# Layer 1 experts by sorted rows: units of one expert each, with outputs gathered back

## The edit

A row's rank of each expert, which `gates` computes, is kept. A new stage `dispatch` counts, for each half of the rows (25 and 24 blocks), the rows of each expert, and gives each pair of row and expert a place in a list sorted by expert, in which each expert begins at a multiple of 256. It makes the list of row numbers by matmuls of one-hot tiles (`hoth`, 128 x 50 x 60 for the tile of a place, and `hotl`, 128 x 50 x 128 for the row in it, in each half), and a list of each unit's expert. There are always 30 units of 256 places in the first half and 29 in the second, which is enough for any routing.

`experts` then does, for each of 59 units: gather its 256 rows from DRAM by two indirect DMAs of GpSimd, fetch its expert's first two weight matrices from DRAM, transpose the rows on TensorE, compute layers 1 and 2 with plain float32 matmuls and layer 3 with the three float32r passes as before, add the bias, and store the outputs to DRAM (`t_ys`). The outputs are gathered back, two rows for each row, by two indirect DMAs a block, and added to X with their gates. The blocks 0 to 20 are gathered back between the units from number 38 on; the others after the last unit's gather, those of the second half when all units are stored. `turn_and_route` stores rows in place of transposed rows, and only the third weights are loaded and split ahead.

```diff
+def dispatch(nc, prefix, GT, rank, ex, tri, gr, slot, gsel, ids, eid):
...
+        UH = HB + ex - 1
+        TILES = 2 * UH
...
+            for s in range(2):
+                n = BLOCKS[s]
+                pool.wait_ge(hoth_ready, s + 1)
+                nc.gpsimd.tensor_tensor(
+                    byb[s][:, 0:2 * n, :].rearrange("p (n c) t -> p n (c t)", c=2),
...
+                nc.scalar.activation(byp[:, 0:2 * n, :], hoth[:, 0:2 * n, :], ACT.Copy,
+                                     scale=pid[:, 0:1]).then_inc(byp_ready, 1)
...
+                n = 2 * BLOCKS[s]
+                for k in range(n):
+                    nc.tensor.matmul(psI[s][:, :], hotl[s][:, k, :], byp[:, k, :], start=k == 0, stop=False)
+                    last = nc.tensor.matmul(psI[s][:, :], hotl[s][:, k, :], byb[s][:, k, :],
+                                            start=False, stop=k == n - 1)
...
+            mark_tiles(0)
+            mark_rows(0)
+            mark_tiles(1)
+            mark_rows(1)
...
 def experts
...
+        UH = HB + EX1 - 1
+        UNITS = 2 * UH - 1
+        R = 8
+        Y = 4
+        LATE = 4
+        HELD = (3, 4)
...
+        FIRST = UH + R
+        def steps(stages):
+            for u in range(UNITS + LATE):
+                for lag, stage in stages:
+                    if 0 <= u - lag < UNITS:
+                        stage(u - lag)
+        def chosen(eng, u):
+            return at(eng.value_load(eid[0:1, u:u + 1], min_val=0, max_val=EX1 - 1))
+        @block.gpsimd
+            def take(u):
+                wait(pool, turned, u - R + 1)
+                for q in range(2):
+                    pool.indirect_dma_start(
+                        out=rows[u % R][:, q, :], out_offset=None, in_=t_row,
...
+            def take_back(b):
+                if b == 0:
+                    for s in range(2):
+                        pool.wait_ge(y_stored[s], 16 * ((UH + 1 - s) // 2))
+                if b == HB:
+                    for s in range(2):
+                        pool.wait_ge(y_stored[s], 16 * ((UNITS + 1 - s) // 2))
+                wait(pool, added, 2 * (b - Y + 1))
+                for c in range(2):
+                    pool.indirect_dma_start(
+                        out=back[b % Y][:, c, :], out_offset=None, in_=t_ys[b // HB],
...
+            for u in range(UNITS):
+                if u >= FIRST:
+                    take_back(u - FIRST)
+                take(u)
+            for b in range(UNITS - FIRST, BLOCKS):
+                take_back(b)
+        @block.tensor
+            def turn(u):
+                pe.wait_ge(landed[u % R], 32 * (u // R + 1))
+                wait(pe, hT_ready, u - 1)
+                for q in range(2):
+                    for k in range(KD):
+                        last = nc.tensor.transpose(psT[u % 2][:, k, q * P:(q + 1) * P],
+                                                   rows[u % R][:, q, k * P:(k + 1) * P], ident[:, :])
+            def hidden(l):
+                def stage(u):
+                    pe.wait_ge(held_in[l][u % HELD[l]], 16 * (u // HELD[l] + 1))
+                    pe.wait_ge((hT_ready, mid_ready)[l], (u + 1) * (1, KD)[l])
+                    wait(pe, (mid_ready, full_ready)[l], u * KD)
                     for j in range(KD):
                         for k in range(KD):
-                            for a, b in PASSES:
...
+                            last = nc.tensor.matmul(psH[l][j][:, 0:W], held[l][u % HELD[l]][:, k, j * P:(j + 1) * P],
+                                                    x[:, k, :], start=k == 0, stop=k == KD - 1)
+            def rows_of(u):
+                e = chosen(pe, u)
+                pe.wait_ge(hid_ready, u + 1)
+                wait(pe, y_ready, u - 1)
+                for q in range(2):
                     for k in range(KD):
                         for a, b in PASSES:
+                            of = w3[a][:, e, k, :].rearrange("p a c -> p (a c)")
...
+            steps(((LATE, rows_of), (-1, turn), (2, hidden(1)), (0, hidden(0))))
+        @block.scalar
...
+            steps(((-1, turn), (2, take(1)), (0, take(0))))
+        @block.vector
...
+            steps(((LATE, take_rows), (2, low), (0, add_early)))
+            for b in range(UNITS - FIRST, BLOCKS):
+                add(b)
+        @block.sync
...
+            def hold(l):
+                def stage(u):
+                    e = chosen(sp, u)
+                    wait(sp, made[l], (u - HELD[l] + 1) * KD)
+                    k = u % HELD[l]
+                    sp.dma_start(held[l][k][:, :, :].rearrange("p k c -> p (k c)"),
+                                 (w1_in, w2_in)[l][:, e, :, :].rearrange("p a k c -> p (a k c)")).then_inc(held_in[l][k], 16)
...
+            steps(((-2, hold(0)), (0, hold(1)), (LATE, store), (0, give_early)))
...
 def gnn_ffn
...
-                whole = [r.sb(f"whole{l}", [P, EX1, KD, D]) for l in range(3)]
+                whole = r.sb("whole", [P, EX1, KD, D])
...
+            gates(nc, "gate1", S, GT, EX1, tri, rank)
+            dispatch(nc, "disp1", GT, rank, EX1, tri, gr, slot, gsel, ids, eid)
+            experts(nc, "ex1", X, t_row, t_ys, slot, gsel, ids, eid, ident, e1_w1, e1_w2, w3, [b1, b2], b3, out)
```

More of the change, by code:

```diff
@@ L1771, in _, with columns, mark_tiles, mark_rows @@
             nc.scalar.activation(t1[:, :], t0[:, :], ACT.Sqrt).then_inc(std_ready, 1)
-def experts(nc, prefix, X, t_hT, GT, weights, biases, out_bias, out_dram):
+def dispatch(nc, prefix, GT, rank, ex, tri, gr, slot, gsel, ids, eid):
+    with ExitStack() as stack:
+        m = Mem(nc, stack, prefix)
+        BLOCKS = (HB, VB + 1 - HB)
+        PAD = 16
+        UH = HB + ex - 1
+        TILES = 2 * UH
+        ones = m.sb("ones", [P, P], BF16)
+        under = m.sb("under", [P, P], BF16)
+        mask = m.sb("mask", [P, NB, ex], BF16)
+        run = [m.sb(f"run{k}", [P, 2, PAD + HB, ex]) for k in range(2)]
+        steps_of = m.sb("steps_of", [P, HB])
+        block_of = m.sb("block_of", [P, NB])
+        pid = m.sb("pid", [P, 1])
+        over = m.sb("over", [P, 2, ex, HB])
+        units = m.sb("units", [P, 2, ex])
+        lower = m.sb("lower", [P, 2, ex, ex])
+        base = m.sb("base", [P, 2, ex])
+        start = m.sb("start", [P, 2, ex])
+        place = m.sb("place", [P, 2, HB, ex])
+        mine = m.sb("mine", [P, 2, NB, ex])
+        relf = m.sb("relf", [P, NB, 2])
+        reli = m.sb("reli", [P, NB, 2], I32)
+        loi = m.sb("loi", [P, NB, 2], I32)
+        hii = m.sb("hii", [P, NB, 2], I32)
+        lo = m.sb("lo", [P, NB, 2])
+        hi = m.sb("hi", [P, NB, 2])
+        past = m.sb("past", [P, 2, UH, ex])
+        eidf = m.sb("eidf", [P, 2, UH])
+        hotl = [m.sb(f"hotl{s}", [P, HB * 2, P], BF16) for s in range(2)]
+        hoth = m.sb("hoth", [P, HB * 2, TILES], BF16)
+        byp = m.sb("byp", [P, HB * 2, TILES], BF16)
+        byb = [m.sb(f"byb{s}", [P, HB * 2, TILES], BF16) for s in range(2)]
+        psP = m.ps("psP", [P, NB * ex])
+        psN = m.ps("psN", [P, NB * ex])
+        psI = [m.ps(f"psI{s}", [P, TILES]) for s in range(2)]
+        consts_ready = m.sem("consts_ready")
+        mask_ready = m.sem("mask_ready")
+        counted = m.sem("counted")
+        step = m.sem("step")
+        hotl_ready = m.sem("hotl_ready")
+        hoth_ready = m.sem("hoth_ready")
+        byp_ready = m.sem("byp_ready")
+        byb_ready = m.sem("byb_ready")
+        placed = m.sem("placed")
+        block = stack.enter_context(nc.Block())
+        def columns(t, s):
+            return t[:, s * HB:s * HB + BLOCKS[s], :].rearrange("p n c -> p (n c)").unsqueeze(2)
+        @block.gpsimd
+        def _(pool):
+            for k in range(2):
+                nc.gpsimd.memset(run[k][:, :, 0:PAD, :], 0.0).then_inc(consts_ready, 1)
+            nc.gpsimd.tensor_scalar(steps_of[:, :], gr.iota[:, 0:HB], float(W), None,
+                                    ALU.mult).then_inc(consts_ready, 1)
+            nc.gpsimd.tensor_scalar(block_of[:, :], gr.iota[:, 0:NB], float(P), None,
+                                    ALU.mult).then_inc(consts_ready, 1)
+            nc.gpsimd.tensor_scalar(pid[:, :], gr.diff[:, 0:1], -1.0, None, ALU.mult).then_inc(consts_ready, 1)
+            pool.wait_ge(consts_ready, 5)
+            for s in range(2):
[3 more added lines that the diff above has]
+                    byb[s][:, 0:2 * n, :].rearrange("p (n c) t -> p n (c t)", c=2),
+                    hoth[:, 0:2 * n, :].rearrange("p (n c) t -> p n (c t)", c=2),
+                    block_of[:, s * HB:s * HB + n].unsqueeze(2).to_broadcast([P, n, 2 * TILES]),
+                    ALU.mult).then_inc(byb_ready, 1)
+        @block.scalar
+        def _(act):
+            act.wait_ge(consts_ready, 5)
+            for s in range(2):
+                n = BLOCKS[s]
+                act.wait_ge(hoth_ready, s + 1)
+                wait(act, placed, s)
+                nc.scalar.activation(byp[:, 0:2 * n, :], hoth[:, 0:2 * n, :], ACT.Copy,
```

(206 more changed lines are left out.)

93 lines of the change are left out of this document (32 added, 61 removed).

## The program it belongs to

```python
rh = jax.nn.relu(features @ router_w1 + router_b1)
expert_logits = jax.nn.softmax(rh @ router_w2 + router_b2, axis=-1)
top_w, top_i = jax.lax.top_k(expert_logits, TOP_K)
routing_weights = jax.nn.softmax(top_w, axis=-1)
h1 = jax.nn.relu(jnp.einsum('bsd,edh->bseh', features, expert_w1) + expert_b1)
h2 = jax.nn.relu(jnp.einsum('bseh,ehf->bsef', h1, expert_w2) + expert_b2)
expert_out = jnp.einsum('bsef,efo->bseo', h2, expert_w3) + expert_b3
sel = jnp.take_along_axis(expert_out, top_i[:, :, :, None], axis=2)
combined = jnp.sum(sel * routing_weights[..., None], axis=2)
...
x = x + _L1_ffn_ref(_layernorm(x, axis=-1)[None], ...)[0]
```

## Where the time went without the edit

| | |
|---|---|
| Time before, median of 3 runs | 5312.07 us (5307.72 to 5318.83) |
| Profiled execution, its own time | 5320.13 us |
| Its span in the trace | 5317.1 us |
| Instructions | 80,808 |
| TensorE matmul busy | 4029.2 us, 76% |
| VectorE busy | 3346.5 us, 63% |
| GpSimd busy | 2812.3 us, 53% |
| ScalarE busy | 2069.9 us, 39% |
| Mean granted TensorE clock | 0.891 of full speed |
| HBM read, written | 271.62 MB, 56.53 MB |

### Its profile

The page is one execution under the profiler, slowest core; times in us unless marked ns, Lnnn a source line. Parts: engine busy times, 40 slices in busy tenths (PEclk is TensorE's granted clock), DMA queues, the critical chain, the costliest instruction groups (busy, mean ns, idle before and its releaser), DMA issues. The chain is left out here.

```text
span 5317.1 us, 80808 instructions
## 1 busy us (share of the span) xinstructions
PE 4029.2 (76%) x25396; PEld 3563.7 (67%) x25396; DVE 3346.5 (63%) x6579; ACT 2069.9 (39%) x3333; POOL 2812.3 (53%) x2722
## 2 busy tenths in 40 slices
PE   3666565554999999999999991565655666489999
PEld 3444444434999999999999991444444444378888
DVE  6777777765777777777777778622222223656666
ACT  2000000003777777777777771200000000455555
POOL 1777777754766666666666660277777774000000
PEclk8888888875999999999999996788888888799999
DMA  3222222212121211222222215233333332200000
GB/s 108 55 55 56 55 55 55 55 40 102 37 45 43 43 42 41 45 43 43 43 41 45 43 41 201 90 103 104 103 103 105 104 104 60 92 21 24 16 24 15
DMA packets 185372, 331.82 MB, mean 62 GB/s; under 512 B 58610, under 2 KB 101084, under 8 KB 181148
## 3 DMA queue, kind: packets, MB, share of 16 engines
q0 software_dynamic: 99328, 177.64, 15.2%
q1 hardware_dynamic: 82188, 144.16, 8.0%
q10 hardware_dynamic: 3600, 6.56, 0.4%
HBM read 271.62 MB, written 56.53 MB: 62 GB/s over the span
## 5 line engine op out<-in xcount | busy, mean ns | idle before, releaser
L1435 POOL DMA_INDIRECT rgraph_rows<-t_src,rgraph_stage x1024 | 1188.6, 1161 | 691.8 <-DVE rgraph_val L1509 385.0
L1522 DVE TENSOR_TENSOR rgraph_wide<-rgraph_hoth,rgraph_part 128x680 fp32r<-128x680 f32 x1024 | 832.0, 865 | 377.5 <-PE rgraph_sums L1653 350.5
L518 POOL DMA_INDIRECT gin_rows<-t_row,gin_stage x832 | 786.8, 946 | 487.8 <-issue 266.1
L1653 PE MATMUL rgraph_sums<-rgraph_wide,rgraph_hot 128*128 128x340 f32 x6144 | 1024.6, 322 | 18.1 <-DVE rgraph_wide L1522 13.4
L1653 PEld LDWEIGHTS rgraph_sums<-rgraph_wide,rgraph_hot 128*128 128x128 f32 x6144 | 959.2, 189 | 31.1 <-issue 21.5
L518 POOL DMA_INDIRECT att_rows<-t_msg,att_stage x832 | 785.3, 944 | 269.2 <-issue 266.4
L658 PE MATMUL att_psW<-att_val,att_hot 128*128 128x260 f32 x1664 | 541.9, 496 | 444.8 <-DVE att_val L584 280.7
L658 PE MATMUL gin_psW<-gin_rows,gin_hot 128*128 128x256 f32 x1664 | 539.5, 495 | 437.6 <-DMA gin_rows<-t_row,gin_stage 248.7
L658 PEld LDWEIGHTS att_psW<-att_val,att_hot 128*128 128x128 f32 x1664 | 412.5, 254 | 574.0 <-issue 485.3
L658 PEld LDWEIGHTS gin_psW<-gin_rows,gin_hot 128*128 128x128 f32 x1664 | 416.3, 256 | 560.7 <-issue 477.5
L1564 ACT ACTIVATE rgraph_hot<-rgraph_iota,rout_lo 128x384 fp32r<-128x384 f32 x1024 | 546.2, 604 | 295.4 <-PE rgraph_sums L1653 282.3
(11 more groups left out here) (277 smaller groups left out, 5970.0 us busy)
## 6 DMA issues: line engine op xcount, KB each, us to landing
rgraph_lob<-t_lo SPq DMA_DIRECT2D x128, 256.0 KB, 3.3
t_y<-rgraph_y SPq DMA_DIRECT2D x100, 256.0 KB, 2.4
addex_y<-t_y SPq DMA_DIRECT2D x25, 1024.0 KB, 4.9
rgraph_rows<-t_src,rgraph_stage POOLq DMA_INDIRECT x1024
att_rows<-t_msg,att_stage POOLq DMA_INDIRECT x832, 2.5
gin_rows<-t_row,gin_stage POOLq DMA_INDIRECT x832, 2.8
all_X<-x_in SPq DMA_DIRECT2D x1, 6400.0 KB, 21.1
t_hT<-proj_hT SPq DMA_DIRECT2D x25, 256.0 KB, 2.1
```

The source lines that it names most:

```text
L518: pool.indirect_dma_start(out=rows[s][:, t, :], out_offset=None, in_=table, in_offset=bass.IndirectOffsetOnAxis(ap=stage[s][:, t:t + 1], a ...
L1435: pool.indirect_dma_start(out=rows[s][:, t, :], out_offset=None, in_=table_src, in_offset=bass.IndirectOffsetOnAxis(ap=stage[s][:, t:t + 1 ...
L1522: done = nc.vector.tensor_tensor(wide[c % 2][:, p, :, :, :], hoth[:, tiles, :].unsqueeze(3).to_broadcast([P, TC, H3, SC]), part[:, p, tile ...
L1653: done = nc.tensor.matmul(sums[:, b, 0:H3 * SC], hot[:, t, b * P:(b + 1) * P], wide[c % 2][:, p, t - c * TC, :, :].rearrange("p n c -> p ( ...
```

## A guess before measuring

TensorE was taken to bound the layer 1 expert stage. Replacing its 654 us, 5312 - 654 + 50 (dispatch) + 8 (fill) + 389 (units) + 7 (drain) + 68 (gathering back) - 7 (splits) = 5173 us; predicted 5175, range 5115 to 5250.

## Measured

Faster: a run takes 3.9% less time than it did.

The changed kernel took 5106.34 us (median of 4 runs, 5103.55 to 5108.14), the kernel before 5314.95 us beside it (4 runs, 5307.72 to 5318.83): a ratio of 0.9609, 95% interval 0.9592 to 0.9625, 208.6 us less. The forecast was 5175 us with a range of 5115 to 5250, so the direction was right and the time lies 9 us under the range.

The account below looks back on a forecast made before the run.

Parts of the forecast that it names:

- TensorE bounds the stage before and the units after: Layer 1 expert stage: TensorE's matmuls set its length, 8.46 us a unit before; new units also priced by TensorE.
- A unit of 6.6 us: Expert stage: 256-row unit, 6.2 us of matmuls and transposes, 6.6 with register loads and gaps; 59 units take 389 us.
- `dispatch`, the new stage that sorts the rows, near 50 us: Ahead of the units, not hidden: one-hot tiles 21 us, some 25 small operations of 0.47 us, and placing matmuls.
- Filling the pipe 8 us and draining it 7: Both ends of the 59 units, not hidden: 8 us to fill the pipe, 7 us to drain it.
- 68 us for gathering the outputs of the last 24 blocks back after the last unit: Kernel's end, not hidden: 48 gathers at 1.27 us make 61 us, with latency 68.
- 7 us fewer ahead of the stage: Ahead of the expert stage: two weight splits fewer give back 7 us.
- The rival, a granted clock of 0.5 through the units: Expert stage: interrupted units sink the clock, 59 units of 12.5 us, 738 us, kernel about 5520 us; chance of slower 0.05.
- Gathers, fetches and evacuations hidden: Within a unit: GpSimd's two gathers, 2.5 us, and ScalarE's evacuations, some 3.5 us, stay under TensorE; fetches got no separate price.

## Afterwards

### Why the prediction was right in direction and too high by 69 us

The main cause of the gain is the number of pairs of row and expert that are computed: 59 x 256 = 15,104 instead of 49 x 128 x 6 = 37,632. With the old units kept and only as many of them run as make 15,360 pairs, the kernel took 4940.6 us, 374 us under the 5314.9 us of the kernel before. The changed kernel took 5106.3 us: sorting, the new unit and the gathering back together give 166 us of that back. TensorE's busy time in the stage fell from 639.3 to 316.1 us.

Point by point, with the trace's figures:

- **TensorE bounds the stage before and the units after: right.** In the middle of the stage a unit of 512 rows took 8.46 us of matmuls without a gap before; after, one of 256 rows takes 5.31 us, also without a gap, at a granted clock of 1.00 (2.4 GHz). With four of a unit's eight float32 matmuls left out, units fell by 1.73 us, exactly the matmuls' time.
- **A unit of 6.6 us: this is the step that failed.** The forecast put a new unit of 256 rows at 8 float32 matmuls at 0.47 us (3.76), four transposes at 0.25 us (1.00), layer 3 at 1.44 us and 0.4 us for register loads and gaps. Measured are 3.46, 0.44, 1.42 and 0: 1.29 us less, and with 59 units 76 us, more than the whole error. The largest share, 0.56 us a unit, is the transposes: the forecast took one for a matmul of half the columns, but done twice in each unit they added 0.43 us a unit and 25 us to the stage, 0.108 us each, where 128 columns of a float32 matmul would take half of 0.4325 us, 0.216, an estimate from the 256 measured. The allowance for register loads and gaps was 0.4 us; with the weights of layer 3 taken from one fixed expert, so that TensorE loads no register, the stage got 1.7 us shorter in all, 0.03 us a unit, and the unit still took 5.31 us. The matmuls, 0.4325 us each in the stream, had been priced from a group of two that took 1.03 us, in which the wait for the last one's end is included (four in a group show 1.89 us where the chain gives 1.73, so 0.16 us of it); that made 0.30 us a unit.
- **`dispatch`, the new stage that sorts the rows, near 50 us: near in number, 53.4 us, partly by luck.** The forecast reckoned it from the one-hot tiles, and these took 19.8 us (3.28, 6.82, 3.16 and 6.55), as priced from the number of elements. But 13.4 us of them lie beside GpSimd's products of the other tiles with the block numbers, 11.64 and 11.25 us, and lengthen nothing. These products, 22.9 us on the path, have no term in the forecast.
- **Filling the pipe 8 us and draining it 7: near.** The first transpose starts 7.0 us after `dispatch` (4708.7 to 4715.7 us). The part with the units took 325.2 us, 59 x 5.31 = 313.3 of it for the units, so 11.9 us for both ends; the forecast had 404 us for the part (8, 389 and 7).
- **68 us for gathering the outputs of the last 24 blocks back after the last unit: right**, 70.7 us. With 24 of its 48 gathers left out the stage was 28.9 us shorter, so the issuing on GpSimd sets it. The Trainium skill, page "DMA: Bandwidth & Descriptors", section "SWDGE vs HWDGE vs iDMA", says that for DMAs issued from GpSimd a core of it computes the descriptors in software. The trace agrees in that GpSimd is busy 0.95 us for each gather of 128 rows and idle 0.30 us before the next; what it does in that time the trace does not show.
- **7 us fewer ahead of the stage, since two of three weights are no longer split there: right in size.** VectorE's part of the splits took 9.90 us before and takes 3.36. The stage ahead, `gates`, ends 7.4 us earlier in the two profiled runs, but 2.3 us of that were there before the splits, and other traces of the changed form end it up to 6 us earlier still.
- **The rival, a granted clock of 0.5 through the units: did not come.** The clock is 1.00 from 4720 us to 5020 us, in which TensorE was idle 0.9 us in all. It is at the lower level after stretches in which TensorE did next to nothing, so the last matmuls of `dispatch` and the first transposes of the units still run at it.
- **Gathers, fetches and evacuations hidden: right, but by little in one stretch.** With the weights fetched only once the kernel took 5102.7 us, 3.6 us less with overlapping ranges. While outputs are gathered back between the last 21 units, GpSimd's four gathers take 5.0 us of a unit's 5.31 us; a faster unit on TensorE can bring no more than the difference there. With half of the contraction left out the stage was 64.5 us shorter instead of 102, about what the first 38 units alone give (38 x 1.73 = 65.7).

Plain float32 was dear: for 512 rows layers 1 and 2 now take 2 x 3.46 = 6.92 us where three float32r passes took 5.58, and the transposes come on top. It could be priced ahead. The Trainium skill, page "FP8 and Floating Point Precision", section "TensorE Precision Notes", says that true float32 takes four passes through the array. The trace agrees: 0.4325 us for 256 columns is 4.05 times 256 / 2.4 GHz, 0.1067 us, and four one-pass matmuls of layer 3, of as many columns (12 in 1.42 us), take 0.47.

### What to carry to other kernels

Price an operation in a stream from a stretch where it runs in a stream: count the records of a group, and divide by what the chain gives them, not by a lone group whose last latency is in it. When most of a computation is skipped, first ask what the old form would take on the work that is left; the distance to the new time, here 166 us, is what the new form costs: 48 us of it are dearer units, and the exposed parts of the bookkeeping (here 53 us ahead and 71 us behind) are the next things to hide. A stage can come out at the forecast time by another path than the one reckoned, as `dispatch` did, so read which engine's work ends last there before you shorten anything in it. And before a bounding engine is made faster, read how far under it the next one lies, stretch by stretch: here GpSimd with 5.0 us under 5.31 us.

### What the runs showed of the hardware that was not expected

- A float32 transpose of 128 columns takes 0.108 us in the stream (eight in 0.87 us) at the 2.4 GHz level, half of what a float32 matmul would take for as many columns (0.216 us, half of the 0.4325 measured for 256), and has one record where such a matmul has two. The Trainium skill, page "TensorE: Matmul & The Clock Gate", section "Terms", has a transpose mode four times faster for FP32; this case shows a factor of two, and its trace does not say whether these transposes run in that mode.
- Loading a register from SBUF and computing an address from it before each unit's layer 3 cost TensorE no more than 0.03 us a unit (1.7 us over 59 units between two traces); a unit took 5.31 us with and without them.
- Row gathers landed sooner (median 3.2 us against 4.0, longest 4.5 against 7.4) when 111 fetches of 256 KB were left out, without an effect on the time that can be told.
- Multiplying a bf16 tile of 128 x 3,000 took GpSimd 11.64 us (by a tile of block numbers) and ScalarE 2.79 us (by one number for each partition). VectorE made the tile, by a comparison, in 3.28 us.
